# The grouped 5x5 convolution as four products per group, over 4x4 blocks of the image

**Trace summary.** One profiled execution on the slowest core, in us unless ns is written; L12 is line 12 of the kernel. 1 busy time (PEld: TensorE's weight loads), 2 busy tenths in 40 slices (PEclk: granted clock), 3 DMA queues, 4 the chain that ended last, 5 costly groups with the idle time before them and its releaser, 6 DMA issues.

```text
span 250.0 us, 5302 instructions
## 1 busy us (share of the span) xinstructions
PE 194.6 (78%) x1744; PEld 162.7 (65%) x1744; DVE 172.4 (69%) x524; ACT 119.7 (48%) x255; POOL 146.0 (58%) x150
## 2 busy tenths in 40 slices
PE   0289999999999989678538469039799899998761
PEld 0234988999899989655316333029699799997230
DVE  2979948283549632688778678707689799997462
ACT  2375058030600180335675667217688688885200
POOL 3049999779999821000577777601546566767250
PEclk9999999999999999999875559858999999999855
DMA  5900005142002002063011115145788787771473
GB/s 164 356 15 0 3 0 189 53 192 96 1 3 84 0 4 76 0 202 136 28 48 53 55 54 139 56 156 171 242 276 283 241 266 267 264 248 54 128 271 126
DMA packets 21258, 31.25 MB, mean 125 GB/s; under 512 B 3432, under 2 KB 10864, under 8 KB 21104
## 3 DMA queue, kind: packets, MB, share of 16 engines
q1 hardware_dynamic: 18096, 24.12, 28.7%
q0 software_dynamic: 2272, 4.69, 5.8%
q10 hardware_dynamic: 864, 2.10, 2.2%
HBM read 13.92 MB, written 6.73 MB: 83 GB/s over the span
## 4 chain that ended last, share of the span: by engine, by line
DVE 23%; PE 18%; POOL 17%; issue 12%; SPq 12%; DMA 9%; ACT 6%; ACTq 0%; DVEq 0%; POOLq 0%
POOL ar_t L332 15%; PE ps L1078 11%; SPq L391 5%; DVE ar_t L985 4%; SPq L386 4%; DMA bandf<-in_band 3%; DVE ar_t L998 3%; DMA ar_qf<-rank_rows 2%; ACT ar_t L607 2%; DMA xs<-expert_rows 2%; DVE w1p L973 2%; SPq L379 2%; PE ps L1105 2%; DVE ar_ln L754 2%; PE ps L1118 1%
## 5 line engine op out<-in xcount | busy, mean ns | idle before, releaser
L332 POOL TENSOR_TENSOR ar_t<-bandf,pwt 128x640 f32<-128x640 f32 (+1 forms) x56 | 61.1, 1130 | 13.2 <-DVE ar_ln L720 13.2
L479 POOL DMA_INDIRECT rank_rows<-ar_t,xs x39 | 38.8, 994 | 32.9 <-DVE ar_t L998 32.3
L1078 PEld LDWEIGHTS ps<-ar_x,ar_t 128*128 128x128 f32 x480 | 54.4, 190 | 1.8 <-issue 1.3
L1078 PE MATMUL ps<-ar_x,ar_t 128*128 128x128 f32 (+2 forms) x480 | 55.2, 274 | 0.3 <-POOL ar_t L332 0.3
L474 POOL DMA_INDIRECT expert_rows<-ar_t,rt x32 | 31.2, 975 | 35.5 <-DVE ar_t L923 26.7
L1031 PE MATMUL ps<-ar_ln 128*128 128x128 f16 x468 | 33.9, 225 | 0.0
L1286 PE MATMUL ps<-w2p,ar_t 128*128 x156 | 32.2, 273 | 0.9 <-DVE ar_t L998 0.9
L1031 PEld LDWEIGHTS ps<-ar_ln 128*128 128x128 f16 x468 | 29.3, 101 | 0.0
L987 DVE SCALAR_TENSOR_TENSOR ar_t<-ar_t 128x512 f16<-128x512 f32 x39 | 27.0, 692 | 1.3
L496 ACT ACTIVATE kvt<-ps 128x512 f32<-128x512 f32 x16 | 8.7, 597 | 38.5 <-PE ps L1093 29.5
L496 ACT ACTIVATE ar_t<-ps 128x512 f32<-128x512 f32 x39 | 23.3, 597 | 7.7 <-PE ps L1031 3.2
(11 more groups left out here) (147 smaller groups left out, 340.3 us busy)
## 6 DMA issues: line engine op xcount, KB each, us to landing
ar_ln<-w1p SPq DMA_DIRECT2D x39, 256.0 KB
xs<-expert_rows SPq DMA_DIRECT2D x39, 65.0 KB
wst<-in_w SPq DMA_DIRECT2D x8, 256.0 KB, 3.6
ar_ln<-in_w SPq DMA_DIRECT2D x4, 512.0 KB, 5.6
bandf<-in_band SPq DMA_DIRECT2D x3, 640.0 KB, 7.9
ar_ln<-in_x_tok SPq DMA_DIRECT2D x4, 256.0 KB, 4.2
ar_u<-in_x_ch ACTq DMA_DIRECT2D x1, 1024.0 KB, 4.8
ar_qf<-rank_rows SPq DMA_DIRECT2D x4, 256.0 KB, 4.5
```

The lines of the kernel that those rows point to most:

```text
L332: ins = engine.tensor_tensor(out[:, o, g0:g1], band, w.unsqueeze(2).unsqueeze(3).broadcast_to(shape), ALU.mult)
L479: pool.indirect_dma_start(back_d, bass.IndirectOffsetOnAxis(ap=xs[t % XS][:, C + 1:C + 2].bitcast(U32), axis=0), yy[u], None).then_inc(s_y ...
L1078: ins = mm_(out[:, :, y0:y1], th[h % 2][:, at:at + P], xpv[ty][:, :, g, y0 + dy:y1 + dy], start=dy == 2, stop=dy == 1)
```

**Old kernel.**

| quantity | before |
|---|---|
| median time | 252.18 us (251.24 to 252.54, 3 runs) |
| profiled execution | 251.82 us, span 250.0 us |
| PE busy | 194.6 us (78%) |
| PEld busy | 162.7 us (65%) |
| DVE busy | 172.4 us (69%) |
| ACT busy | 119.7 us (48%) |
| POOL busy | 146.0 us (58%) |
| mean granted TensorE clock | 0.904 of full speed |
| all convolution products (PE, L1078) | 55.2 us in 480 records, two to a product |
| all matrix builds (POOL, L332) | 61.1 us in 56 instructions |

**Task.**

```python
x = x + conv_ref(_ln_c(x), ...)
t = _to_tokens(x)
t = t + ffn_ref(_ln_t(t), ...)

def conv_ref(x, w_qkv, w_dw, w_pw, w_proj, bn...):
    qkv = _conv(x, w_qkv)                                   # 1x1, 128 -> 384
    agg = _conv(_conv(qkv, w_dw, groups=384), w_pw, groups=48)   # 5x5 depthwise, then 1x1 in groups of 8
    qkv = concatenate([qkv, agg], axis=1)                   # 16 heads of 16
    q, k, v = split(qkv, 3); q = relu(q); k = relu(k); v = [v, 1]
    vk = einsum('bhds,bhes->bhde', v, k)                    # sums over the image: order of tokens is free
    out = einsum('bhde,bhes->bhds', vk, q)
    y = _conv(out[:, :, :-1] / (out[:, :, -1:] + EPS), w_proj)
    return batch_norm(y)

def ffn_ref(x, W_g, w1, b1, w2, b2):                        # token by token
    top_w, top_idx = top_k(softmax(x @ W_g), 2)
    h = gelu(x @ w1[e] + b1[e]); y = h @ w2[e] + b2[e]      # for the two experts chosen
    return sum of top_w * y
```

**Change tried.** The partitions now hold 8 channels of a group times the 16 pixels (ry, rx) of a residue modulo 4, and the free axis holds image, group and the 4 x 4 blocks of the image. Pixels with ry >= 2 (rx >= 2) belong to a block grid shifted by two, so that a 5x5 window touches 2 x 2 neighbouring blocks: four products per group, each over all 128 columns (8 images x 16 blocks), instead of five over 112 to 128. The padding is a fifth row and column of blocks: which side is zero depends on the partition, so ScalarE copies the side over with a scale of 0 or 1 per partition (`edges`), for type 0 after each chunk, for types 1 and 2 in one go; GpSimd's zero fills go. The matrices of a half are 8 x 4 x 128 wide instead of 8 x 5 x 128. The host gives the tokens in residue order (`spots`); the convolution's own output has its blocks in the shifted order, which a product with a permutation matrix (`turn`) puts right where before there was a transpose against the identity. In the loop over tiles TensorE's `up(t + 2)` now comes before `x_transpose(t + 3)`. The weights of the 1x1 convolution share their memory with the later row buffers.

```diff
...
@@ -64,11 +65,18 @@
 _W = [("ident", P), ("ones", P), ("less0", P), ("hm", P), ("hm8", HEADS),
-      ("iota", E), ("ebase", E + 1), ("jt", TAB), ("pad", 2 * E), ("ids", 2 * NT)]
+      ("edge", 4), ("turn", 2 * P), ("iota", E), ("ebase", E + 1), ("jt", TAB), ("pad", 2 * E), ("ids", 2 * NT)]
 COL, CW = {}, 0
 for _n, _w in _W:
     COL[_n] = (CW, CW + _w)
     CW += _w
+
+
+def spots():
+
+    ry, rx, m, n = np.meshgrid(*[np.arange(Q)] * 4, indexing="ij")
+    i, j = (m - (ry >= 2)) % Q, (n - (rx >= 2)) % Q
+    return ((Q * i + ry) * WW + Q * j + rx).reshape(-1)
@@ -93,6 +101,14 @@
     put("iota", np.arange(E)[None, :])
+    low, right = p % 16 // Q >= 2, p % Q >= 2
+    put("edge", np.stack([right, ~right, low, ~low], 1))
+    turn = np.zeros((2, P, P))
+    for half in range(2):
+        for a in range(P):
+            r, by, bx = a // 16 % Q, a % 16 // Q, a % Q
+            turn[half, a, a // 16 * 16 + (by + half) % Q * Q + (bx + (r >= 2)) % Q] = 1
+    put("turn", turn.transpose(1, 0, 2).reshape(P, 2 * P))
     put("ebase", np.arange(E + 1)[None, :] * REGION)
...
@@ -197,10 +213,10 @@
-        XN = B * GG * PADY
+        XN = B * GG * (Q + 1) * (Q + 1)
         ar_x = Arena("ar_x", TY * XN)
         xp = [ar_x(XN) for _ in range(TY)]
-        xpv = [a.rearrange("p (b g y) -> p b g y", b=B, g=GG) for a in xp]
+        xpv = [a.rearrange("p (b g k l) -> p b g k l", b=B, g=GG, l=Q + 1) for a in xp]
         ar_x.again()
...
@@ -324,9 +341,9 @@
             n, g = h // 2 % 2, h % 2 * GG // 2
-            shape = [P, g1 - g0, KS, WW]
-            band = bandf[n][:].rearrange("p (g d x) -> p g d x", d=KS, x=WW)[:, g + g0:g + g1]
-            out = th[h % 2].rearrange("p (g d c x) -> p c g d x", d=KS, c=CI, x=WW)
+            shape = [P, g1 - g0, ND, WW]
+            band = bandf[n][:, 0:BW].rearrange("p (g d x) -> p g d x", d=ND, x=WW)[:, g + g0:g + g1]
+            out = th[h % 2].rearrange("p (g d c x) -> p c g d x", d=ND, c=CI, x=WW)
             for o in range(CI):
...
@@ -425,10 +442,6 @@
-            for a in xpv:
-                a = a.rearrange("p b g y -> p (b g) y")
-                nc.gpsimd.memset(a[:, :, 0:2], 0.0).then_inc(s_pads, 1)
-                nc.gpsimd.memset(a[:, :, PADY - 2:PADY], 0.0).then_inc(s_pads, 1)
             nc.gpsimd.memset(kvv[:, :, 2 * C:2 * C + 1], 1.0).then_inc(s_pads, 1)
...
@@ -506,6 +521,18 @@
                 ins.then_inc(s_xn[1], 1)
+
+            def edges(ty, c0, c1):
+
+                act.wait_ge(s_xp, ty * CH + c1)
+                a = xpv[ty][:, 2 * c0:2 * c1].rearrange("p b g k l -> p (b g) k l")
+                right, left, low, high = (const("edge")[:, i:i + 1] for i in range(4))
+                copy(a[:, :, 0:Q, Q], a[:, :, 0:Q, 0], right)
+                copy(a[:, :, 0:Q, 0], a[:, :, 0:Q, 0], left).then_inc(s_side, 1)
+                edged[0] += 1
+                act.wait_ge(s_side, edged[0])
+                copy(a[:, :, Q], a[:, :, 0], low)
+                copy(a[:, :, 0], a[:, :, 0], high).then_inc(s_edge[ty], c1 - c0)
...
@@ -561,14 +588,18 @@
                 qkv_out(1, c)
+                edges(0, c, c + 1)
             for c in range(CH):
                 for i in range(2):
                     kv0_out(c // 2, c % 2 * 2 + i)
                 qkv_out(2, c)
-            for n in range(4):
+            edges(1, 0, CH)
+            for n in range(2):
                 w_hi(n)
-
-            act.wait_ge(s_xp, TY * CH)
+            edges(2, 0, CH)
+            for n in range(2, 4):
+                w_hi(n)
+
             nc.scalar.dma_start(xch, x_ch).then_inc(s_xch, 16)
@@ -724,15 +755,13 @@
                 dve.wait_ge(s_qf, n + 1) if ty < 2 else dve.wait_ge(s_q0, c + 1)
-                src = ps[2 + n % 4].rearrange("p (y x) -> p x y", x=WW)
+                src = ps[2 + n % 4].rearrange("p (b s t) -> p s b t", b=2, s=WW)
                 if n >= 2:
                     dve.wait_ge(s_xp, n - 1)
-                v.transpose(u1[n % 2].rearrange("p (a b) -> p a b", b=32), src).then_inc(s_fw, 1)
+                v.transpose(u1[n % 2].rearrange("p (s b t) -> p s b t", s=WW, b=2), src).then_inc(s_fw, 1)
                 dve.wait_ge(s_fw, n + 1)
-                if n == 0:
-                    dve.wait_ge(s_pads, 2 * TY + 1)
                 src = u1[n % 2].rearrange("p (x g e) -> p g e x", x=WW, g=GG)
-                dst = xpv[ty][:, 2 * c:2 * c + 2, :, 2:2 + HH].rearrange("p b g y -> p g b y")
+                dst = xpv[ty][:, 2 * c:2 * c + 2, :, 0:Q, 0:Q].rearrange("p b g k l -> p g b k l")
                 v.transpose(dst, src).then_inc(s_xp, 1)
@@ -751,7 +780,7 @@
                     src = u2.rearrange("p (g q e x) -> p q x g e", q=CH, e=2, x=WW)[:, c]
-                    v.transpose(dwf[:, c * CN:(c + 1) * CN].rearrange("p (y x) -> p x y", x=WW), src).then_inc(s_b2, 1)
+                    v.transpose(dwf[:, c * CN:(c + 1) * CN].rearrange("p (b s t) -> p s b t", b=2, s=WW), src).then_inc(s_b2, 1)
@@ -1065,17 +1094,16 @@
                 if n % 4 == 0:
-                    pe.wait_ge(s_xp, CH * (ty + 1))
+                    pe.wait_ge(s_edge[ty], CH)
                 if n >= 2:
                     pe.wait_ge(s_b1, n - 1)
                 for i in range(4):
                     g = (n % 4) * 4 + i
-                    out = ps[n % 2][:, i * P:(i + 1) * P].rearrange("p (b y) -> p b y", y=HH)
-
-                    for dy in (2, 0, 4, 3, 1):
-                        y0, y1 = (max(0, 2 - dy), min(HH, HH + 2 - dy)) if dy != 1 else (0, HH)
-                        at = (g % 8 * KS + dy) * P
-                        ins = mm_(out[:, :, y0:y1], th[h % 2][:, at:at + P], xpv[ty][:, :, g, y0 + dy:y1 + dy], start=dy == 2, stop=dy == 1)
+                    out = ps[n % 2][:, i * P:(i + 1) * P].rearrange("p (b k l) -> p b k l", k=Q, l=Q)
+                    for d in range(ND):
+                        at = (g % 8 * ND + d) * P
+                        x = xpv[ty][:, :, g, d // 2:d // 2 + Q, d % 2:d % 2 + Q]
+                        ins = mm_(out, th[h % 2][:, at:at + P], x, start=d == 0, stop=d == ND - 1)
                 ins.then_inc(s_tz, 1)
@@ -1167,7 +1195,8 @@
                     for i in range(CT):
-                        ins = nc.tensor.transpose(ps[2 + s][:, i * P:(i + 1) * P], otv[:, s, c * CT + i], ident)
+                        out, tile = ps[2 + s][:, i * P:(i + 1) * P], otv[:, s, c * CT + i]
+                        ins = mm_(out, tile, const("turn")[:, i % 2 * P:(i % 2 + 1) * P], start=True, stop=True) if s else nc.tensor.transpose(out, tile, ident)
                     ins.then_inc(s_ott, 1)
@@ -1299,10 +1328,10 @@
             def step(t, u, k, at):
+                if exists(at, 2):
+                    up(t + 2)
                 if exists(at, XB):
                     x_transpose(t + XB)
-                if exists(at, 2):
-                    up(t + 2)
                 down(t, held[t], u % 2)
@@ -1346,15 +1375,16 @@
-    x = np.asarray(x).reshape(B, C, HW)
+    x = np.asarray(x).reshape(B, C, HW)[:, :, spots()]
     tok = x.transpose(0, 2, 1).reshape(NT, P, C).transpose(1, 0, 2).reshape(P, NT * C)
     wq = np.concatenate([parted(a).T for a in typed(L0_conv_w_qkv)], 1)
     dw = typed(L0_conv_w_dw).reshape(TY, GG, CI, KS, KS)
-    band = np.zeros((CI, WW, TY, GG, KS, WW), dw.dtype)
-    for xi in range(WW):
-        for xo in range(max(0, xi - 2), min(WW, xi + 3)):
-            band[:, xi, :, :, :, xo] = dw[:, :, :, :, xi - xo + 2].transpose(2, 0, 1, 3)
+    band = np.zeros((CI, Q, Q, TY, GG, 2, 2, Q, Q), dw.dtype)
+    for yi, xi, k, l, yo, xo in np.ndindex(Q, Q, 2, 2, Q, Q):
+        dy, dx = (Q * (d - (i >= 2)) + i - o + 2 for d, i, o in ((k, yi, yo), (l, xi, xo)))
+        if 0 <= dy < KS and 0 <= dx < KS:
+            band[:, yi, xi, :, :, k, l, yo, xo] = dw[:, :, :, dy, dx].transpose(2, 0, 1)
...
```

More of the change, by code:

```diff
@@ L45 @@
 KS = 5
-PADY = HH + KS - 1
+Q = 4
+ND = 4
 HEADS = 8
@@ L136, in build @@
         ident = const("ident")
-        wq = sb("wq", TY * C)
-        pwt = sb("pwt", TY * GG * CI)
+        xsb = sb("xs", XS * ROW)
+        wq = xsb[:, 0:TY * C]
+        pwt = xsb[:, TY * C:TY * C + TY * GG * CI]
         pwv = pwt[:].rearrange("p (k o) -> p k o", o=CI)
@@ L153, in build @@
         trih, onesh, identh = (csh[:, i * P:(i + 1) * P] for i in range(3))
-        xsb = sb("xs", XS * ROW)
         xs = [xsb[:, i * ROW:(i + 1) * ROW] for i in range(XS)]
@@ L210, in build @@
         ggv = [a.rearrange("p (t e) -> p t e", e=E) for a in gg]
-        BW = GG * KS * WW
-        bandf = [sb(f"bandf{i}", BW) for i in range(2)]
+        BW = GG * ND * WW
+        bandf = [sb(f"bandf{i}", B * NW) for i in range(2)]
         padrow = bandf[0][:, 0:E * ROW]
@@ L218, in build @@
         aev = [a.rearrange("p (b c) -> p b c", c=NW) for a in aex]
-        TW = GG // 2 * KS * P
-        ar_t = Arena("ar_t", 2 * TW)
-        th = [ar_t(TW) for _ in range(2)]
+        TW = GG // 2 * ND * P
+        ar_t = Arena("ar_t", 9088)
```

(15 more changed lines are left out.)

**Outcome.** New time over old: 1.0101, so slower.

The changed kernel took 254.7 us (253.23 to 257.69, 10 runs) against 252.58 us for the kernel before (10 runs, measured side by side with it): ratio 1.0101, 95% interval 1.0064 to 1.0139. The forecast was 247 us.

What follows compares the result with a forecast made beforehand. The prediction took TensorE, with GpSimd building matrices just ahead of it, to bound the convolution. It summed -11 us saved, +5.5 late start and +0.4 permutation product to about -5 us: 247.0 us, range 243.0 to 250.5 us.

Steps and rivals of the forecast that it cites:

- TensorE as the bound: Convolution, 24 to 102 us: TensorE is close to full, with GpSimd building matrices just ahead of it.
- its saving, 11 us: Convolution on TensorE: a piece takes about 3.7 us, and twelve pieces give back 12 x 0.9 = 11 us.
- The late start: First convolution piece: waits for ScalarE's edge copies until about 29.5 us instead of 23.95, so 5.5 us late.
- The edges of the other types fall where TensorE still has other work: ScalarE's edge copies for the other two types: TensorE has other work meanwhile; no cost was counted.
- GpSimd would keep step: Matrix building for the convolution: GpSimd's 61.1 us falls by a fifth to 49 us, letting it keep step.
- the saving would not be eaten by a wait: Convolution: the change acts on TensorE and GpSimd at once, so neither's saving is lost waiting for the other.
- The size of the copies: ScalarE's small edge copies behind each chunk: about 0.37 us each, making 2.1 to 2.2 us a chunk.
- The permutation product: Turning back the convolution half: a product instead of a transpose, 0.93 for 0.66 us, perhaps 0.4 us on the path.
- The stages behind would move forward unchanged: Stages behind 102 us, after the convolution: they should move forward unchanged, with no gain or loss of their own.
- the loop's new order count for nothing: Loop over tiles: its new order of TensorE work was counted as nothing.
- VectorE and ScalarE pace the loop: Loop behind the convolution: VectorE and ScalarE set its pace, the reason given for counting nothing for its new order.
- The strongest way to a slower kernel: Convolution products: input runs of four read slower, 0.28 us a product, nothing given back, 258 us; chance of slower 0.07.

**Why the forecast of a gain was wrong.**

The forecast was 247.0 us: 11 us saved on TensorE, 5.5 us lost by a late start, 0.4 us by the permutation product. The measured time was 254.7 us, 1.01 of the kernel before. Below, a piece is 4 of the 48 groups of the convolution, 12 in all, and a type one third of them.

**The main cause.** The edge copies that the change puts on ScalarE cost more than the convolution saved. With all 24 left out and everything else of the change kept, the kernel took 241.8 us, 0.960 of the kernel before, and its convolution ended 9.7 us earlier than before; with them it took 1.010 of it. They delay the end of the convolution by 11.1 us (the last result is turned back at 103.40 us with them, at 92.33 us without). Only half of that was in the forecast.

**TensorE as the bound, right; its saving, 11 us, too large by 2 us.** A piece of 16 products was forecast at 3.7 us, and at full clock it takes 3.72 to 3.73 us, 0.23 us a product. But the two last pieces of 40 products took 8.96 us before, and take 7.46 us now: 0.75 us a piece, 9.0 us for twelve, not 11. Even the forecast's own 4.5 and 3.7 us a piece give 0.8 us and 9.6 us for twelve; it reckoned with 0.9 us.

**The late start, right.** Four small copies behind each chunk of the second type's output put the first piece at 29.5 us; it began at 29.68 us in place of 23.95. Leaving out the copies of type 0 alone put it back to 23.90 us and the seventh piece from 70.08 to 62.10 us; the time was 245.85 us.

**What the late start does to the clock, missed.** The forecast priced the gap at its length. In it TensorE did nothing, and its granted clock fell from 1.0 to 0.5 (2.4 to 1.2 GHz) by 28 us; the first two pieces took 9.89 us, where the last two, at full clock, took 7.46: another 2.4 us. With the gap filled by products of no use the clock stayed at full and the first two took 7.69 us, so 2.2 us of these go with the clock. The Trainium skill, in "TensorE: Matmul & The Clock Gate", section "What's actually happening", says that the throttled state is the default and activity releases it; by that rule the trace agrees, 0.50 granted in the gap and 0.92 from 34 to 38 us under work. In device time this share was not resolved: the kernel with the gap filled took 1.0096 of the kernel before (1.0055 to 1.0136), the changed one 1.0101.

**"The edges of the other types fall where TensorE still has other work", wrong.** This is the step that failed outright. It asked whether TensorE needed those edges yet, and it did not; it didn't ask what else stood behind them in ScalarE's queue. That was the split of w2, the second weights of the experts, which ScalarE rounds to f16 and of which GpSimd computes the remainder. In the trace the eight copies, 8.0 us in the chain of waits (2.32 + 1.67 + 2.29 + 1.69), ran ahead of parts of that split and held them up. GpSimd does its own part of the split ahead of the matrices for the seventh and eighth piece; it began these at 61.09 us, before the change at 54.12 us, and had them at 70.0 us. TensorE stood still for 2.7 us and began the seventh piece at 70.08 us, 5.9 us later than before. So two more sentences of the forecast failed with it: that GpSimd would keep step, and that the saving would not be eaten by a wait. GpSimd's building itself fell from 61.1 to 50.9 us, near the 49 us forecast. With the same work, but each half of ScalarE's part of the split put ahead of the four edge copies that it had stood behind, that wait was gone, the seventh piece began at 66.42 us, and the kernel took 248.0 us, 0.9851 of the kernel before (0.9797 to 0.9906). With one order of that queue the kernel is slower than before, with the other faster. The Trainium skill, in "TensorE: Matmul & The Clock Gate", section "Architectural detail: the array is 16× 32×32, not 1× 128×128", calls ScalarE's queue a strict FIFO; the trace agrees, as the split began at 51.16 us, right behind the last two copies of type 1, which ran from 49.48 us for 1.67 us.

**The size of the copies.** They were priced by a copy of 128 x 128 with contiguous operands, 0.37 us. The small ones took 0.44 us (rows of a block edge) and 0.52 us (columns), overlapping a little; a chunk with its four copies took 2.1 us, as forecast. The forecast gave those of types 1 and 2 no price; they took 4.0 us a type in the chain of waits.

**The permutation product, 0.8 us, not 0.4.** From the last turned-back result to the first statistics of the second normalisation the kernel before took 10.97 us (102.03 to 113.00 us), the changed one 11.78 us (103.40 to 115.18), and with the split put first, where the chain has the same steps as before, 11.70 us. Turning a chunk takes eight records of TensorE where four stood before.

**The stages behind would move forward unchanged, and the loop's new order count for nothing: neither contradicted nor tested.** From those statistics to the end of the span both profiled executions took 137.0 us. But no run changed the loop's order alone, and the six other kernels with the new order took 134 to 136.2 us there, so a gain or loss of a few us can't be ruled out. That VectorE and ScalarE pace the loop is open as well: a tile took 1.44 us in both, the chain of waits followed VectorE through the loop before the change and TensorE after it, and from 180 to 220 us of the kernel before TensorE was busy for 38.8 of 40 us, VectorE for 35.3 and ScalarE for 32.7.

The sum with these sizes: -9.0 + 5.7 + 2.4 + 2.4 (2.7 us of waiting where 0.3 stood before) + 0.8 = +2.3 us. The two profiled spans differ by +2.2 us. So close a match is in part luck, as the stages behind vary by more than that from kernel to kernel.

The strongest way to a slower kernel had been that products read from runs of four elements take 0.28 us. They don't: 0.23 us. The kernel came out slower by another way.

What stays open: with the split first, 2.7 of the 6.6 us between the profiled spans came from behind the convolution, where the chain had one break of 1.22 us with TensorE waiting for nobody in place of three of 0.70 to 1.04 us. No run tells what sets their number. The profile counts DMA packets of the kind "instruction" (14 and 11 in two queues of the changed kernel), and whether their loading has to do with the breaks was not tested. Of the 3.9 us up to the end of the convolution, 3.0 us are shown as the order's: the wait of 2.7 us, and the seventh piece at 3.72 in place of 3.99 us. The other 0.9 us are an earlier start and first two pieces of 9.12 in place of 9.89 us, which the order does not touch. By the 3.0 us alone the kernel would be about level with the one before (an estimate: 1.0101 less 3.0 of 252.6 us is 0.998).

**What to carry to other kernels.**

Work moved to an engine with idle time is free only if nothing behind it in that engine's queue is wanted sooner: follow what comes next in the queue, through every engine it feeds, not just who waits for the new work. A late start on TensorE should be priced with the clock that it comes back to. Where a change saves on the bounding engine and adds to another, try the order of the other's queue before judging the change.

**What the runs showed that was not expected.**

The time of ScalarE's copies with a scale per partition depended on the layout of the elements. By form, in the changed kernel between 14 and 110 us (count, then busy us and mean ns):

```profile
L511 ACT ACTIVATE ar_x<-ar_x,cst 128x512 f32<-128x512 f32 x4 | 4.8, 1252 | 0.0
...
L511 ACT ACTIVATE ar_x<-ar_x,cst 128x128 f32<-128x128 f32 x8 | 3.8, 524 | 0.0
L511 ACT ACTIVATE ar_x<-ar_x,cst 128x640 f32<-128x640 f32 x4 | 3.4, 893 | 0.1
L511 ACT ACTIVATE ar_x<-ar_x,cst 128x160 f32<-128x160 f32 x8 | 3.1, 439 | 0.1
```

The 512 elements are the columns of the block edge, every fifth f32 (20 bytes apart); the 640 are rows of five contiguous ones. The columns took 1252 ns, and 1.90 ns for each further element ((1252 - 524) / 384); the rows 893 ns and 0.95 ns ((893 - 439) / 480). The Trainium skill, in "SBUF — State Buffer", section "Door 1: The DMA port swizzle", says that SBUF has lines of 16 bytes and that each access which crosses to a new line pays, so that f32 can be strided by four for free; the trace agrees in its direction, at a stride of five, with twice the time per element. No run varied the stride, so the cause is not shown. TensorE, which read blocks in runs of four f32 at a step of five, showed no such price: 0.23 us a product.
